# Pair products that alternate between the halves of the rows, and weight pieces issued from two queues

**Profiler page.** One profiled execution on the slowest core, in us unless ns is written; L12 is line 12 of the kernel. 1 busy time (PEld: TensorE's weight loads), 2 busy tenths in 40 slices (PEclk: granted clock), 3 DMA queues, 4 the chain that ended last, 5 costly groups with the idle time before them and its releaser, 6 DMA issues.

```text
span 83.2 us, 898 instructions; the slowest of 8 cores (80.5 to 83.2 us)
## 1 busy us (share of the span) xinstructions
PE 68.6 (82%) x284; PEld 47.8 (57%) x284; DVE 53.2 (64%) x100; ACT 41.7 (50%) x69; POOL 29.5 (35%) x31
## 2 busy tenths in 40 slices
PE   0599759926999999997996089969999998899990
PEld 0243123405788888884883055548979885658860
DVE  5910006786587885938763456955399997979970
ACT  6000045546455647454960699392796615397001
POOL 0187734878787854887880000000000000000000
PEclk9999995696599999999999999999999999999999
DMA  0697899999999989899968579996998738910000
GB/s 6 89 273 253 227 285 303 294 279 267 294 189 308 201 263 358 220 350 136 242 213 334 212 196 323 280 339 166 334 349 218 208 92 150 365 81 0 0 0 0
DMA packets 6040, 18.09 MB, mean 217 GB/s; under 512 B 1267, under 2 KB 1364, under 8 KB 6036
## 3 DMA queue, kind: packets, MB, share of 16 engines
q1 hardware_dynamic: 5204, 17.19, 69.2%
q0 software_dynamic: 832, 0.85, 7.0%
HBM read 18.04 MB, written 0.00 MB: 217 GB/s over the span
## 4 chain that ended last, share of the span: by engine, by line
DMA 51%; PE 18%; DVE 15%; ACT 11%; issue 2%; SPq 1%; ACTq 0%; DVEq 0%
DMA w_raw<-w 51%; DVE w_lo L256 11%; PE sums L379 9%; PE side L347 8%; ACT w_hi L420 7%; DVE weighed L566 3%; ACT by_row L445 3%; SPq L284 1%; PE side L406 1%; ACT x_hi L431 1%; DVE x_lo L561 1%; SPq L271 0%; ACT y L470 0%; ACT x_hi L460 0%; PE side L357 0%
## 5 line engine op out<-in xcount | busy, mean ns | idle before, releaser
L256 DVE TENSOR_TENSOR w_lo<-w_raw,w_hi 128x1024 fp32r<-128x1024 f32 (+3 forms) x32 | 35.6, 1133 | 21.9 <-ACT w_hi L420 21.9
L420 ACT CAST w_hi<-w_raw 128x1024 fp32r<-128x1024 f32 (+3 forms) x32 | 30.6, 979 | 6.9 <-DMA w_raw<-w 6.8
L313 POOL DMA_INDIRECT z<-emb,idx x24 | 26.8, 1115 | 10.3 <-issue 5.9
L379 PE MATMUL sums<-w_hi,x_hi 128*128 128x512 f32 (+3 forms) x60 | 20.8, 423 | 7.2 <-ACT w_hi L420 3.8
L379 PE MATMUL sums<-w_lo,x_hi 128*128 128x512 f32 (+3 forms) x60 | 20.0, 409 | 0.4 <-DVE w_lo L256 0.3
L379 PE MATMUL sums<-w_hi,x_lo 128*128 128x512 f32 (+3 forms) x60 | 19.3, 397 | 0.0
L379 PEld LDWEIGHTS sums<-w_hi,x_hi 128*128 128x128 f32 (+1 forms) x60 | 10.5, 196 | 11.5 <-ACT x_hi L431 4.2
L379 PEld LDWEIGHTS sums<-w_lo,x_hi 128*128 128x128 f32 (+1 forms) x60 | 11.0, 193 | 5.1 <-DVE w_lo L256 3.2
L379 PEld LDWEIGHTS sums<-w_hi,x_lo 128*128 128x128 f32 (+1 forms) x60 | 11.6, 193 | 2.5
L401 PE MATMUL sums<-ident 128*128 128x512 f32 x8 | 6.7, 1013 | 3.1 <-DVE ident L497 3.1
L431 ACT CAST x_hi<-x_turned 128x128 fp32r<-128x128 f32 x12 | 3.0, 296 | 10.5 <-DVE x_turned L511 10.5
(11 more groups left out here) (34 smaller groups left out, 25.3 us busy)
## 6 DMA issues: line engine op xcount, KB each, us to landing
w_raw<-w SPq DMA_DIRECT2D x14, 512.0 KB, 5.7
w_raw<-w SPq DMA_DIRECT2D x14, 489.0 KB, 5.9
w2b<-w SPq DMA_DIRECT2D x1, 1001.0 KB, 6.4
w_raw<-w SPq DMA_DIRECT2D x3, 192.0 KB, 5.0
by_row<-w SPq DMA_DIRECT2D x1, 512.0 KB, 6.1
by_row<-w SPq DMA_DIRECT2D x1, 489.0 KB, 7.6
z<-emb,idx POOLq DMA_INDIRECT x24, 6.0
w_raw<-w SPq DMA_DIRECT2D x1, 174.8 KB, 4.3
```

Source lines behind the costliest of these rows:

```text
L256: return compute.tensor_tensor(w_lo[0:rows_of(k), split_slot(k), columns(n)], w_raw[0:rows_of(k), raw_slot(k), columns(n)], w_hi[0:rows_of ...
L313: pool.indirect_dma_start(out=z[:, g, m, :], out_offset=None, in_=emb, in_offset=bass.IndirectOffsetOnAxis(ap=idx[:, at:at + 1], axis=0), ...
L379: last = nc.tensor.matmul(sums[c][:, 0:WIDTH[c]], x[0:rows, k - 1, :], w[0:rows, split_slot(k), COL[c]:COL[c] + WIDTH[c]], start=False, st ...
L420: nc.scalar.copy(w_hi[0:rows_of(k), split_slot(k), columns(n)], w_raw[0:rows_of(k), raw_slot(k), columns(n)]).then_inc(w_hi_done, 1)
```

**Old kernel.**

- measured times, us: 85.93, 85.02, 90.9
- profiled execution, us: 85.01
- its span on the slowest core (7), us: 83.2 (cores: 80.5 to 83.2)
- busy, share of the span: PE 82%, DVE 64%, PEld 57%, ACT 50%, GpSimd 35%
- chain that ended last, by engine: DMA 51%, PE 18%, DVE 15%, ACT 11%
- pair products: matmul records (L347): 64, 6.9 us busy, 276 ns mean
- reading of them (L454 on ACT, L526 on DVE): 8 each, 323 and 376 ns
- weight pieces on their way, issue to landing: median 5.7 us (512 KB), 5.9 us (489 KB)
- w2, 1001 KB, issue to landing: 6.4 us

**Task.**

```python
# B = 1024, N_FIELDS = 26, K = 64, HID = 325 + 26*64 + 13 = 2002
sparse_embed = emb_tables[field_idx[None, :], x_sparse]      # (B, 26, 64)
z = sparse_embed.reshape(B, N_FIELDS * K)
gram = jnp.einsum('bik,bjk->bij', sparse_embed, sparse_embed)
inner = gram[:, iu, ju]                                      # 325 pairs, i < j
dnn_in = jnp.concatenate([x_dense, z, inner], axis=-1)
h = jax.nn.relu(dnn_in @ w1 + b1)                            # w1 is 2002 x 2002
out = jax.nn.sigmoid(h @ w2 + b2)
```

**Modification.** The eight products of a set are now four of the lower half of the partitions and four of the upper half, in turn, and each half writes into a PSUM bank of its own; the reading of a set follows that order. A weight piece with an odd number from 5 to 29 is issued by ACT, just ahead of its split of the piece three earlier and after the same waits that SyncE had; SyncE issues the others, and the order of the pieces is the same.

```diff
--- before.py
+++ after.py
@@ -214,6 +214,15 @@
         def set_slices(g):
             return side[:, 1024 * (g % 2):1024 * (g % 2) + QUAD // SETS * P]
 
+        def set_part(rows, g, s):
+            whole = set_slices(g)[rows, :].rearrange("p (h j c) -> p h j c", h=2, c=P)
+            return whole[:, :, :, FIELDS * s:FIELDS * (s + 1)]
+
+        def gram_part(rows, g):
+            t, part = divmod(g, 2)
+            whole = gram[rows, 2 * RUN * t:2 * RUN * (t + 1), :].rearrange("p (h e j) f -> p h e j f", h=2, e=2)
+            return whole[:, :, part]
+
         def tail_slice(j):
             return side[:, 512 * j:512 * j + P]
 
@@ -231,6 +240,26 @@
 
         def split_slot(k):
             return (k - 1) % SPL
+
+        def from_act(n):
+            return n % 2 == 1 and n >= 5 and PIECES[n][0] < KT - 1
+
+        def load_piece(engine, issuer, n):
+            k, cs = PIECES[n]
+            if k > RAW:
+
+                low_made(engine, PIECE_OF[k - RAW, cs[0]])
+            half, first = divmod(COL[cs[0]], HALF_WIDTH)
+            width = sum(WIDTH[c] for c in cs)
+            if k == 0:
+                issuer.dma_start(w_first[:, columns(n)], w1[k, half, :, first:first + width]
+                                 ).then_inc(w_in_first[cs[0] // 2], 16)
+            elif k < KT - 1:
+                issuer.dma_start(w_raw[:, raw_slot(k), columns(n)], w1[k, half, :, first:first + width]
+                                 ).then_inc(w_in[raw_slot(k)][cs[0] // 2], 16)
+            else:
+                issuer.dma_start(w_raw[0:LAST_LOADED, raw_slot(k), columns(n)],
+                                 w1[k, half, 0:LAST_LOADED, first:first + width]).then_inc(w_in_last[cs[0]], 16)
 
         def piece_loaded(engine, n):
             k, cs = PIECES[n]
@@ -269,26 +298,15 @@
         @block.sync
         def _(sp):
             sp.dma_start(idx[:], x_sparse).then_inc(idx_in, 16)
-            for n, (k, cs) in enumerate(PIECES):
-                if n >= IN_FLIGHT:
-                    piece_loaded(sp, n - IN_FLIGHT)
+            for n in range(len(PIECES)):
                 if n == SMALL_AT:
                     sp.dma_start(tail[:, 0:DENSE], x_dense).then_inc(dense_in, 16)
                     sp.dma_start(bias2[:], b2).then_inc(b2_in, 16)
-                if k > RAW:
-
-                    low_made(sp, PIECE_OF[k - RAW, cs[0]])
-                half, first = divmod(COL[cs[0]], HALF_WIDTH)
-                width = sum(WIDTH[c] for c in cs)
-                if k == 0:
-                    sp.dma_start(w_first[:, columns(n)], w1[k, half, :, first:first + width]
-                                 ).then_inc(w_in_first[cs[0] // 2], 16)
-                elif k < KT - 1:
-                    sp.dma_start(w_raw[:, raw_slot(k), columns(n)], w1[k, half, :, first:first + width]
-                                 ).then_inc(w_in[raw_slot(k)][cs[0] // 2], 16)
-                else:
-                    sp.dma_start(w_raw[0:LAST_LOADED, raw_slot(k), columns(n)],
-                                 w1[k, half, 0:LAST_LOADED, first:first + width]).then_inc(w_in_last[cs[0]], 16)
+                if from_act(n):
+                    continue
+                if n >= IN_FLIGHT:
+                    piece_loaded(sp, n - IN_FLIGHT)
+                load_piece(sp, nc.sync, n)
             sp.dma_start(w2b[:], w2.broadcast_to([P, HID])).then_inc(w2_in, 16)
             sp.wait_ge(y_done, 1)
             sp.dma_start(out.rearrange("r o -> o r"), y[0:1, :]).then_inc(out_done, 16)
@@ -341,13 +360,14 @@
                 if g >= 2:
                     pe.wait_ge(gram_act, g - 1)
                     pe.wait_ge(gram_dve, g - 1)
-                t, h = divmod(g, 2)
-                for j in range(RUN):
-                    rows = slice(K * h, K * (h + 1))
-                    last = nc.tensor.matmul(set_slices(g)[:, P * j:P * j + SIDES * FIELDS],
-                                            by_row[rows, t, SIDES * j:SIDES * (j + 1), :].rearrange("p s f -> p (s f)"),
-                                            by_row[rows, t, SIDES * j:SIDES * (j + 1), 0:FIELDS],
-                                            start=True, stop=True)
+                for j in range(RUN // 2):
+                    for h in range(2):
+                        rows = slice(K * h, K * (h + 1))
+                        four = by_row[rows, t, SIDES * (RUN // 2 * part + j):SIDES * (RUN // 2 * part + j + 1), :]
+                        to = RUN // 2 * P * h + P * j
+                        last = nc.tensor.matmul(set_slices(g)[:, to:to + SIDES * FIELDS],
+                                                four.rearrange("p s f -> p (s f)"), four[:, :, 0:FIELDS],
+                                                start=True, stop=True)
                 last.then_inc(gram_made, 1)
 
             def transpose_tail(j):
@@ -417,6 +437,8 @@
 
                     act.wait_ge(w_used, split_so_far(PIECE_OF[k - SPL, cs[0]]))
                 piece_loaded(act, n)
+                if n + IN_FLIGHT < len(PIECES) and from_act(n + IN_FLIGHT):
+                    load_piece(act, nc.scalar, n + IN_FLIGHT)
                 nc.scalar.copy(w_hi[0:rows_of(k), split_slot(k), columns(n)],
                                w_raw[0:rows_of(k), raw_slot(k), columns(n)]
                                ).then_inc(w_hi_done, 1)
@@ -450,8 +472,7 @@
                 act.wait_ge(gram_made, g + 1)
                 for s in (0, 1):
                     rows = slice(QUAD * s, QUAD * (s + 1))
-                    of = set_slices(g)[rows, :].rearrange("p (m c) -> p m c", c=P)[:, :, FIELDS * s:FIELDS * (s + 1)]
-                    last = nc.scalar.copy(gram[rows, RUN * g:RUN * (g + 1), :], of)
+                    last = nc.scalar.copy(gram_part(rows, g), set_part(rows, g, s))
                 last.then_inc(gram_act, 1)
 
             def high_tail(j):
@@ -522,8 +543,7 @@
                 dve.wait_ge(gram_made, g + 1)
                 for s in (2, 3):
                     rows = slice(QUAD * s, QUAD * (s + 1))
-                    of = set_slices(g)[rows, :].rearrange("p (m c) -> p m c", c=P)[:, :, FIELDS * s:FIELDS * (s + 1)]
-                    last = nc.vector.tensor_copy(gram[rows, RUN * g:RUN * (g + 1), :], of)
+                    last = nc.vector.tensor_copy(gram_part(rows, g), set_part(rows, g, s))
                 last.then_inc(gram_dve, 1)
 
             def pick(n):
```

**After the run.** Change in run time: +3.2%.

The changed kernel took 88.19 us (median of 6 runs, 87.65 to 88.66) where the kernel before took 88.09 us with a wide spread (84.77 to 94.16). The ratio of the changed kernel to the one before is 1.032, 95% interval 1.024 to 1.041. Executions in which the cores of one die ran at a lower granted clock are left out of the ratios, and they are why a ratio and the medians beside it can disagree. The forecast was 84.9 us (83.3 to 86.7).

The account below looks back on a forecast made before the run. It took DVE's gapless work after ACT's first split to bound the first tail transpose, so PE's saving counted only partly. From 85.5 us, minus 0.7 (products), plus 0.4 (issuing), minus 0.3 (two queues): about 84.9 us, range 83.3 to 86.7.

Parts of the forecast that it names:

- The products: PE's two blocks of pair products: at full overlap a block falls from 3.46 to about 1.7 us, saving PE 3.4 us.
- What the products are worth: DVE chain to the tail, through ACT's split of the first set: minus 0.85 us at full overlap, 0.4 partial; counted 0.7.
- DVE arriving at 69.24 us by its last pick: First tail transpose: DVE gets there by itself, working without a gap from 60.42 to 69.24, so PE's saving counts only partly.
- The issue's own cost on ACT: ACT's thirteen issues: hidden where ACT has a backlog, but at 46.91 the split directly follows a landing; plus 0.4 us.
- A gain from two queues: Weight stream: two queues in place of one may give 0.2 to 0.3 us back; counted as minus 0.3.
- The step that failed: Pieces 22 to 26: ACT's late arrival delays odd pieces by 1 to 3 us, w2 slips too, at about no cost.
- the 69.8 of the forecast: SyncE's issue of w2: slips from 67.61 to about 69.8 us, landing near 76.2, before its use.
- The other side: Weight stream: ACT, waiting for turned groups, issues odd pieces late; 2 us more gives 87.3; slower by over 2%: 0.15.

**Why the prediction was wrong.**

The main cause: ACT issues the odd weight pieces late, because each issue stands in ACT's program behind work that waits for something else, and the weight stream, with three pieces in flight, never makes that up. With the whole change kept but every issue by ACT moved ahead of that work (and one piece, 27, given back to SyncE), the kernel took 85.44 us and not about 88.2: ratio to before 0.980 (0.969 to 0.991) against 1.032 (1.024 to 1.041).

Point by point:

- **The products.** That products on the two halves of the rows overlap was right, and they overlap almost fully: a block of 32 matmul records took 2.04 us and not 3.46, and its records started 57 ns apart and not 103. The forecast had 1.7 us for a block at full overlap. The Trainium skill, page "TensorE: Matmul & The Clock Gate", Part 3, says that matmuls and weight loads in different row groups of the array run concurrently. The trace agrees, at 1.8 times (103 to 57) and not quite two.
- **What the products are worth** was put at 0.7 us, from 0.85 at full and 0.4 at partial overlap; it was 1.36 us. From the products' start to the first tail transpose the median core took 12.55 us before and 11.19 us with the products changed alone, and that kernel took 84.7 us, 0.98 of before. The first reading by ACT and DVE came 0.89 us earlier. And PE's queue of weight products did bind the first transpose: I had DVE arriving at 69.24 us by its last pick, but the transpose waits for the first pick only, which ended near 68.68, and PE began it at 69.19, so some 0.5 us of PE's saving counted too.
- **The issue's own cost on ACT** was put at 0.4 us. The records show 0.33 to 0.38 us each. With twelve of them in place and prompt, the kernel's ratio to before is that of the kernel with none (0.980, 0.969 to 0.991, against 0.98 without an interval), so no cost of this size shows, though the two were measured on different chips.
- **A gain from two queues** was put at 0.2 to 0.3 us. None shows, though so small a gain could hide: with prompt issues, piece 21 landed at 51.7 us with two queues, and with one at 51.7 us in one kernel and at 50.3 us in another. From issue to landing a piece (4 to 29, median of all cores) took 6.1 us on two prompt queues, and 5.9 and 6.1 us on one. The Trainium skill, page "DMA: Bandwidth & Descriptors", Rules for kernel authors, says that spreading transfers over issuing engines doesn't bring bandwidth, as they run on the same 16 DMA engines, and only saves the issuer's time. These landings agree.
- **The step that failed** is "ACT's late arrival at pieces 22 to 26 delays the odd pieces by 1 to 3 us ... so that costs about nothing". Lateness was looked for only at the end, where there is slack (it was there: piece 29 left 2.9 us late, w2 at 73.2 us on the slowest core and not at the 69.8 of the forecast, and on no core did DVE wait for w2). It began at pieces 5 and 9. Piece 9 left 1.8 us after its turn, since ACT was waiting for a turned group (gathered rows that DVE transposes for ACT to split), which was behind piece 5 on DVE, and piece 5 had itself waited for the first transpose. Piece 21 was late by another 0.9 us for the next turned group, and landed at 55.2 and not 50.3 us. The products then started at 58.4 us in the median core and at 60.6 us in the latest, 2.5 and 4.0 us after before (1.9 and 3.0 us after the kernel with the products changed alone). Set side by side, the slowest cores of the two profiled executions add up: 4.0 us later at the products, 1.1 us less from there to the first tail transpose, 0.3 us more behind it, at a lower clock, are the 3.1 us between the spans of 83.2 and 86.3 us.
- **The other side** was named with its mechanism (ACT, waiting for turned groups, issues so late that the stream falls behind) and 87.3 us, and given a chance of 0.15. The profile of before spoke for more: it has ACT waiting 10.5 us for the turning in six waits, three of them just ahead of the places where it was to issue pieces 9, 15 and 21, and half of the chain that ended last was landings of weight pieces. A delay put into that chain finds no slack to hide in.

How much of the loss is lateness alone is shown from one side. When SyncE issued everything on one queue but held the odd pieces back to about where ACT would have come, the kernel with alternating products took 1.003 of before (0.995 to 1.011), against 0.980 (0.969 to 0.991) with every issue prompt: 2 of the 5 points. The rest came back as well once ACT's issues were prompt, so it needs the lateness. Whether a late piece loses more with two queues, as others pass it (piece 10 left at 20.7, piece 9 at 21.2 us, and piece 9 took 7.5 us to land against 6.0 us when it was held back on one queue, but it also took 7.3 us when it was prompt on one queue, with the products changed alone), or the pieces were only not held back long enough on the one queue, stays open.

**What to carry to other kernels.**

A transfer on the chain must be issued by an engine that has nothing else to wait for, or ahead of every wait that isn't the transfer's own: list what stands before it in the issuer's program and what each of these waits for, back to the stream itself, where it closes a loop. Look for lateness at the start of the stream, not only at its end, since with a fixed number of pieces in flight each string of pieces keeps what it lost. When two parts of a change act in different stages, run them apart before the sum is believed: here 2% of gain was hidden under 5% of loss.

**What was not expected of the hardware.**

The cores drift apart once issues are late. The products' starts of the eight cores lay within 2.6 us before (54.0 to 56.6), 2.3 us with the products changed alone (55.3 to 57.6) and 1.9 us with the whole change issued promptly (55.9 to 57.8). They lay 3.9 us apart with ACT's late issuing alone (56.8 to 60.7), and 5.7 us apart both in the whole change (54.9 to 60.6) and in the copy that held the pieces back on one queue with the alternating products (54.8 to 60.5). These are one execution of each. As the time is that of the slowest core, it lost more than the median core.
